# Linear attention batch by batch over all engines, and the output stored in quarters from within the last layer

## The diff under test

Linear attention: keys and queries are worked batch by batch. The projections use six PSUM banks for q and v, with two tiles to a bank, so that VectorE takes maxima and copies v in pairs. ScalarE has an Exp on a spare column ahead of the copies, and its order of work is keys before queries, by batch; the copies of the turned q stand behind all exponentials. GpSimd scales the exponentials of q by their inverse sums before they are turned; bo goes into the product of context and Wo, since the scaled rows sum to one. Context, its copy, the product and its scaling go by batch. The residual xn is added by TensorE, as a product of xnT with the identity into the same PSUM bank, and the second norm reads PSUM by batch, with ScalarE and GpSimd taking part for the first two batches. TensorE has twelve idle products at the start of the block.

Last layer: it is given the output, and stores each batch of x from its own DMA queue: the first three while the next chunk runs, the last at the end. The block behind it is dropped. Elsewhere helpers of the norm only take other arguments. Parts of the diff, of linear attention first:

```diff
+    PAIRS = TPB // 2
+    BY_ACT = 2
...
+        QV_BANKS = [(4, 5), (0, 1), (2, 3), (4, 5)]
+        def qv_bank(t):
+            b, i = t // TPB, t % TPB // 2
+            return k.bank[QV_BANKS[b][i]][:, t % 2 * 2 * D:(t % 2 + 1) * 2 * D]
...
         @block.gpsimd
@@ -1082,113 +1099,249 @@
             k.clear_past()
             pool.wait_ge(loaded_w, 112)
             pool.wait_ge(norm.xn_ready, NT)
-            pool.tensor_tensor(xb[:], k.xn[:], bcast(bov[:, 0:1], (0, NT), (1, D)), ALU.add).then_inc(pool_order, 1)
-            pool.tensor_tensor(k.x[:], k.x[:], bcast(bet[:, 0:1], (0, NT), (1, D)), ALU.add).then_inc(pool_order, 1)
+            pool.tensor_tensor(k.x[:], k.x[:], bcast(bet[:, 0:1], (0, NT), (1, D)), ALU.add).then_inc(bet_added, 1)
+            for b in range(B):
+                pool.wait_ge(rq_ready, b + 1)
+                for t in range(b * TPB, (b + 1) * TPB):
+                    last = pool.tensor_scalar(qn[:, t, :], qe[:, t, :], rq[:, t:t + 1], 1.0, ALU.mult, ALU.mult)
+                last.then_inc(q_scaled, 1)
+            for b in range(BY_ACT):
+                tiles = slice(b * TPB, (b + 1) * TPB)
+                pool.wait_ge(r_ready, b + 1)
+                pool.tensor_tensor(r[:, tiles, :], r[:, tiles, :], bcast(gam[:, 0:1], (0, TPB), (1, D)), ALU.mult).then_inc(r_scaled, 1)
...
+            def exp_q(b):
+                for t in range(b * TPB, (b + 1) * TPB):
+                    act.wait_ge(qmax_ready, t // 2 + 1)
+                    act.wait_ge(v_ready, t // 2 + 1)
+                    act.activation(qe[:, t, :], qv_bank(t)[:, 0:D], ACT.Exp, bias=nqmax[:, t:t + 1], accum_out=qsum[:, t:t + 1]).then_inc(qe_ready, 1)
...
+            def copy_q(b):
                 act.wait_ge(q_turned, b + 1)
-                act.activation(qeT[:, b, :], k.bank[2 + b % 2][:], ACT.Copy).then_inc(qT_copied, 1)
-            norm2.scalar_sqrt(act)
+                act.activation(qnT[:, b, :], k.bank[2 * (b == 2)][:], ACT.Copy).then_inc(qT_copied, 1)
+            norm.scalar_sqrt(act)
+            act.activation(table[:], k.eps[:], ACT.Exp)
+            norm.copy_batch(act, 0)
+            norm.copy_batch(act, 1)
+            exp_k(0)
+            exp_q(0)
+            norm.copy_batch(act, 2)
+            norm.copy_batch(act, 3)
+            for b in range(1, B):
+                exp_k(b)
+                exp_q(b)
+            for b in range(B):
+                copy_q(b)
+            for b in range(B):
+                tiles = slice(b * TPB, (b + 1) * TPB)
+                act.wait_ge(norm2.var_ready, b + 1)
+                act.activation(norm2.std[:, tiles], norm2.vare[:, tiles], ACT.Sqrt).then_inc(norm2.std_ready, 1)
+                if 0 < b <= BY_ACT:
+                    act.wait_ge(rstd2_ready, b)
+                    for t in range((b - 1) * TPB, b * TPB):
+                        last = act.activation(r[:, t, :], k.bank[b - 1][:, t % TPB * D:(t % TPB + 1) * D], ACT.Identity, bias=moved[:, t:t + 1], scale=norm2.rstd[:, t:t + 1])
+                    last.then_inc(r_ready, 1)
...
+            def maxima(b):
                 dve.wait_ge(k_done, b + 1)
                 dve.tensor_reduce(nkmax[:, b:b + 1], k.bank[6 + b % 2][:], AX_X, ALU.max, negate=True).then_inc(kmax_ready, 1)
-            for b in range(B):
+                for i in range(PAIRS):
+                    t = b * TPB + 2 * i
+                    pair = k.bank[QV_BANKS[b][i]][:].rearrange("p (a d) -> p a d", d=2 * D)
+                    dve.wait_ge(qv_done, b * PAIRS + i + 1)
+                    dve.tensor_reduce(nqmax[:, t:t + 2], pair[:, :, 0:D], AX_X, ALU.max, negate=True).then_inc(qmax_ready, 1)
+                    dve.tensor_copy(v[:, t:t + 2, :], pair[:, :, D:2 * D]).then_inc(v_ready, 1)
+            def inverse_q(b):
+                dve.wait_ge(qe_ready, (b + 1) * TPB)
+                dve.reciprocal(rq[:, b * TPB:(b + 1) * TPB], qsum[:, b * TPB:(b + 1) * TPB]).then_inc(rq_ready, 1)
+            def copy_ke(b):
...
+            maxima(0)
+            maxima(1)
+            inverse_q(0)
+            maxima(2)
+            inverse_q(1)
+            maxima(3)
+            copy_ke(0)
+            inverse_q(2)
+            copy_ke(1)
+            inverse_q(3)
...
+            link(dve.tensor_scalar(rk[:], rk[:], float(D) ** -0.5, None, ALU.mult))
...
+            def copy_ctx(b):
+                dve.wait_ge(ctx_done, b + 1)
+                dve.tensor_copy(ctxT[:, b, :], k.bank[6 + b % 2][:, b * D:(b + 1) * D]).then_inc(ctx_copied, 1)
+            def scale_cw(b):
+                dve.wait_ge(cw_done, b + 1)
+                dve.scalar_tensor_tensor(cw[:, b, :], k.bank[4 + b % 2][:, b * D:(b + 1) * D], rk[:, b:b + 1], bov[:], ALU.mult, ALU.add).then_inc(cw_ready, 1)
+            copy_ctx(0)
+            for b in range(1, B):
+                copy_ctx(b)
+                scale_cw(b - 1)
+            scale_cw(B - 1)
...
+            def statistics(b):
+                dve.wait_ge(out_done, b + 1)
+                norm2.batch_statistics(dve, link, b, k.bank[b][:].rearrange("p (j d) -> p j d", d=D))
+                tiles = slice(b * TPB, (b + 1) * TPB)
+                dve.tensor_scalar(norm2.vare[:, tiles], norm2.mv[:, tiles, 1], LN_EPS, None, ALU.add).then_inc(norm2.var_ready, 1)
+            def inverse(b):
+                tiles = slice(b * TPB, (b + 1) * TPB)
+                dve.wait_ge(norm2.std_ready, b + 1)
+                link(dve.reciprocal(norm2.rstd[:, tiles], norm2.std[:, tiles]))
+                if b < BY_ACT:
+                    dve.scalar_tensor_tensor(moved[:, tiles], norm2.mv[:, tiles, 0], -1.0, norm2.rstd[:, tiles], ALU.mult, ALU.mult).then_inc(rstd2_ready, 1)
+            def add(b):
+                tiles = slice(b * TPB, (b + 1) * TPB)
+                dve.wait_ge(r_scaled, b + 1)
+                dve.tensor_tensor(k.x[:, tiles, :], k.x[:, tiles, :], r[:, tiles, :], ALU.add)
+            def centre(b):
+                for t in range(b * TPB, (b + 1) * TPB):
+                    last = dve.scalar_tensor_tensor(r[:, t, :], k.bank[b][:, t % TPB * D:(t % TPB + 1) * D], norm2.mv[:, t, 0:1], gam[:], ALU.subtract, ALU.mult)
+                link(last)
+            def add_scaled(b):
+                for t in range(b * TPB, (b + 1) * TPB):
+                    dve.scalar_tensor_tensor(k.x[:, t, :], r[:, t, :], norm2.rstd[:, t:t + 1], k.x[:, t, :], ALU.mult, ALU.add)
+            dve.wait_ge(bet_added, 1)
+            statistics(0)
+            statistics(1)
+            inverse(0)
+            statistics(2)
+            inverse(1)
+            centre(2)
+            statistics(3)
+            add(0)
+            inverse(2)
+            centre(3)
+            inverse(3)
+            add_scaled(2)
+            add_scaled(3)
+            add(1)
...
+            def project(b):
+                pe.wait_ge(norm.xnT_ready, b + 1)
                 if b >= 2:
                     pe.wait_ge(ke_ready, b - 1)
                 pe.matmul(k.bank[6 + b % 2][:], wk[:], k.xnT[:, b * T:(b + 1) * T], start=True, stop=True).then_inc(k_done, 1)
-            for b in range(B):
-                pe.wait_ge(qe_ready, (b + 1) * TPB)
+                if b == 2:
+                    pe.wait_ge(norm.xnT_ready, B)
+                if b == 3:
+                    pe.wait_ge(qe_ready, TPB)
+                    pe.wait_ge(v_ready, PAIRS)
+                for t in range(b * TPB, (b + 1) * TPB):
+                    last = pe.matmul(qv_bank(t), k.xnT[:, t * P:(t + 1) * P], wqv[:], start=True, stop=True)
+                    if t % 2:
```

and TensorE's part of it, and the last layer:

```diff
+                        last.then_inc(qv_done, 1)
+            def turn_q(b):
+                pe.wait_ge(q_scaled, b + 1)
+                if b == 0:
+                    pe.wait_ge(v_ready, PAIRS + 1)
+                    pe.wait_ge(qe_ready, TPB + 2)
+                if b == 1:
+                    pe.wait_ge(qT_copied, 1)
+                if b == 2:
+                    pe.wait_ge(v_ready, 2 * PAIRS + 1)
+                if b == 3:
+                    pe.wait_ge(qT_copied, 2)
+                for j in range(TPB):
+                    last = pe.transpose(k.bank[2 * (b == 2)][:, j * P:(j + 1) * P], qn[:, b * TPB + j, :], k.ident[:])
+                last.then_inc(q_turned, 1)
...
+            def product(b):
+                pe.wait_ge(ctx_copied, b + 1)
+                pe.wait_ge(qe_ready, NT)
                 if b >= 2:
-                    pe.wait_ge(ke_copied, b - 1)
+                    pe.wait_ge(cw_ready, b - 1)
+                pe.matmul(k.bank[4 + b % 2][:, b * D:(b + 1) * D], ctxT[:, b, :], wo[:], start=True, stop=True).then_inc(cw_done, 1)
+            def out(b):
+                pe.wait_ge(cw_ready, b + 1)
+                pe.wait_ge(qT_copied, B)
+                pe.wait_ge(ke_copied, B)
                 for j in range(TPB):
-                    last = pe.transpose(k.bank[b % 2][:, j * P:(j + 1) * P], keT[:, b, j * P:(j + 1) * P], k.ident[:])
-                last.then_inc(ke_turned, 1)
```

(144 more changed lines are left out.)

53 lines of the change are left out of this document (18 added, 35 removed).

## What the kernel has to compute

```python
# x: (4, 512, 128); xn = layernorm(x)
q = softmax(xn @ Wq, axis=-1) * 128 ** -0.5
k = softmax(xn @ Wk, axis=-2)                    # over the 512 tokens of a batch
context = einsum('bld,ble->bde', k, xn @ Wv)
y = einsum('bld,bde->ble', q, context) @ Wo + bo
r = y + xn
x = x + (r - mean(r)) * rsqrt(var(r) + 1e-5) * gamma + beta
```

## Baseline

| what | value |
|---|---|
| time, median of three runs | 1659.55 us |
| the profiled execution: its own time, its span | 1658.08 us, 1656.3 us |
| busy in the span: TensorE, VectorE, ScalarE, GpSimd | 84%, 70%, 47%, 44% |
| mean granted TensorE clock | 0.925 of full speed |
| linear attention, first table load to last addition to x | 503.2 to 566.1 us |
| last addition to x in the last layer | 1649.88 to 1650.57 us |
| issue of the output's DMA, end of the span | 1650.84 us, 1656.3 us |

### One profiled run, no edit

The page is one execution under the profiler, slowest core; times in us unless marked ns, Lnnn a source line. Parts: engine busy times, 40 slices in busy tenths (PEclk is TensorE's granted clock), DMA queues, the critical chain, the costliest instruction groups (busy, mean ns, idle before and its releaser), DMA issues. The chain is left out here.

```text
span 1656.3 us, 26894 instructions
## 1 busy us (share of the span) xinstructions
PE 1395.8 (84%) x9143; PEld 947.9 (57%) x9143; DVE 1157.5 (70%) x2844; ACT 776.1 (47%) x1416; POOL 735.2 (44%) x930
## 2 busy tenths in 40 slices
PE   6899999939996549988799899889997787498998
PEld 4233333327873327863477677667883477376886
DVE  7777777374555774557899897698775744759776
ACT  4477777521224112217877573545555311154554
POOL 6733431017632038610288786056663141016665
PEclk9699999959998769998999999899997899789999
DMA  3215410000000000100111110554530000254544
GB/s 105 76 56 152 149 60 2 12 15 26 27 25 12 26 0 27 38 21 12 29 46 39 39 39 20 211 137 120 136 116 7 0 1 1 73 180 118 138 131 106
DMA packets 79467, 104.78 MB, mean 63 GB/s; under 512 B 25232, under 2 KB 45216, under 8 KB 78816
## 3 DMA queue, kind: packets, MB, share of 16 engines
q1 hardware_dynamic: 79344, 103.24, 21.4%
HBM read 92.81 MB, written 10.39 MB: 62 GB/s over the span
## 5 line engine op out<-in xcount | busy, mean ns | idle before, releaser
L579 DVE CUSTOM_DVE_ANT_1 la_neg<-bank,la_table 128x512 f32<-128x512 f32 x256 | 166.3, 688 | 45.3 <-PE bank L676 44.8
L1763 POOL TENSOR_TENSOR lh_h_low<-lh_hidden,lh_h_high 128x512 fp32r<-128x512 f32 x84 | 111.4, 1329 | 156.9 <-ACT lh_h_high L1796 156.7
L1476 DVE TENSOR_TENSOR_SCAN le_h<-le_keep,bank 128x512 f32<-128x512 f32 x128 | 152.6, 1212 | 24.9 <-issue 14.4
L1763 POOL TENSOR_TENSOR lf_h_low<-lf_hidden,lf_h_high 128x512 fp32r<-128x512 f32 x84 | 111.5, 1329 | 109.0 <-ACT lf_h_high L1796 108.7
L1561 PEld LDWEIGHTS bank<-le_diag,le_dtxT 128*128 128x128 f32 x1024 | 126.2, 192 | 57.1 <-issue 41.3
L1561 PE MATMUL bank<-le_diag,le_dtxT 128*128 128x128 f32 x1024 | 133.0, 278 | 20.7 <-DVE le_h L1476 13.4
L510 ACT ACTIVATE la_probT<-bank 128x512 f32<-128x512 f32 x256 | 135.6, 605 | 12.8 <-PE bank L695 10.6
L1786 ACT ACTIVATE bank<-bank 128x512 f32<-128x512 f32 x144 | 83.7, 581 | 61.9 <-PE bank L1951 60.2
L48 PE MATMUL bank<-ident 128*128 128x512 bf16 x168 | 50.0, 464 | 64.0 <-DVEq L894 40.4
L1409 ACT ACTIVATE le_keep<-le_dt,le_A 128x512 f32<-128x512 f32 x128 | 87.2, 711 | 17.4 <-DVE le_h L1476 17.4
L1319 POOL TENSOR_TENSOR le_hc<-le_h,le_c_row 128x512 f32<-128x512 f32 x64 | 81.6, 1274 | 31.2 <-issue 21.8
(11 more groups left out here) (580 smaller groups left out, 3617.5 us busy)
## 6 DMA issues: line engine op xcount, KB each, us to landing
lf_weight<-lf_scratch SPq DMA_DIRECT2D x128, 128.0 KB, 3.0
lh_weight<-lh_scratch SPq DMA_DIRECT2D x128, 128.0 KB, 3.1
le_c_row<-le_scratch SPq DMA_DIRECT2D x32, 256.0 KB, 3.1
la_table<-la_scratch SPq DMA_DIRECT2D x4, 1792.0 KB, 7.3
lf_weight<-lf_scratch SPq DMA_DIRECT2D x64, 64.0 KB, 2.2
lh_weight<-lh_scratch SPq DMA_DIRECT2D x64, 64.0 KB, 2.2
la_bias_parts<-la_scratch_parts SPq DMA_DIRECT2D x12, 248.0 KB, 6.3
lb_w1s<-in_L_ffn_w_dram SPq DMA_DIRECT2D x8, 256.0 KB, 2.8
```

Source lines behind the costliest of these rows:

```text
L579: dve.tensor_tensor_reduce(out=neg[:, u % 2, :].rearrange("p (c i) -> p c i", i=P), in0=k.bank[u % RING1][:].rearrange("p (c i) -> p c i", ...
L1476: dve.tensor_tensor_scan(h[:, i, :], keep[:, i, :], k.bank[4 + q % 2][:], 0.0, ALU.mult, ALU.add).then_inc(scanned, 1)
L1763: pool.tensor_tensor(h_low[:, u % RING, :], hidden[:, u % RING, :], h_high[:, u % RING, :].bitcast(F32), ALU.subtract)\
```

## A guess before measuring

The prediction had ScalarE pacing linear attention's first stage and VectorE alone filling its tail; 1659.55 less 11 for the layer and 2.6 for the final store gave about 1646 us, range 1640 to 1652.

## Timing with the edit

Faster: a run takes 1.2% less time than it did.

| what | before | after |
|---|---|---|
| time, median | 1658.87 us (4 runs, 1656.73 to 1660.14) | 1638.2 us (4 runs, 1636.4 to 1639.47) |
| ratio, 95% interval | | 0.9882 (0.9857 to 0.9907) |
| the profiled execution's span | 1656.3 us | 1636.9 us |

The account below looks back on a forecast made before the run.

Parts of the forecast that it names:

- a block of its own between two layers: Linear attention, 503.2 to 566.1 us: one block between two other layers, so what it saves, the kernel saves.
- first stage: Linear attention's first q/v product to last key exponential: 22.4 us becomes about 14 at ScalarE's pace, saving 8 to 9.
- tail: Linear attention from first output eviction, 547.5 to 566.1 us, VectorE alone: 18.6 us becomes 13 to 14, saving 5.
- middle stage: Linear attention from last key exponential to first output eviction: 11.6 us grows to 13 to 14, counted as minus 2.
- The output's products, doubled by the residual's: In linear attention's tail: TensorE's 4.2 us doubles to 8.4, with about 5 us remaining after the last product.
- The store of a last quarter: Final store of 5.1 us: last quarter needs about 0.9 us transfer plus fixed 1.5, saving 2.6; other quarters hidden.
- The feared slower way: GpSimd's sixteen q scalings, several times VectorE's time, delay turns and hold up TensorE: 1664 us; slower 0.05.
- the sum: Whole kernel: 1659.55 less 11 for linear attention and 2.6 for the final store, about 1646 us.
- the two mis-sized terms: Linear attention, forecast to gain about 11 us, and the final store, forecast to save 2.6.

## Review

### Why the time fell further than forecast

The forecast held that linear attention is a block of its own between two layers, so that what it saves the kernel saves, that ScalarE would set the pace of its first stage, and that VectorE bounds its tail. The shorter linear attention is the main cause of the outcome: the layer went from 63.8 to 51.6 us in the traces, 12.2 of the 20.7 us, and with the new linear attention alone, the output stored as before, the kernel took 1640.91 us, 17.3 us less than before.

Its steps, one by one. The first stage, projections and exponentials, was to save 8 to 9 us because a ping-pong over two PSUM banks ends; it saved 9.1 (32.7 to 23.6 us), and ScalarE's wait ahead of the query exponentials fell from 7.7 to 2.0 us. From the first product of q and v to the last exponential, for which about 14 us were forecast, it took 14.2 instead of 22.3 (22.4 in the forecast). That the number came out is in part luck: the forecast added up ScalarE's work to the whole 14 us, each exponential with its read-out in full and no wait. In the trace exponentials and read-outs overlap; ScalarE was busy for 10.4 of the 14.2 us and idle for 3.9, waiting for VectorE's maxima and copies, and TensorE's products were busy longer, 12.6 us.

The middle stage was to grow by about 2 us, to 13 or 14, since the copies of q come behind all exponentials and their turns alternate over one bank; it grew by 2.4, to 14.0 us, and the context's products did begin only 5.8 us after the last exponential. But TensorE's clock has a part in it that the forecast did not have, a mean of 0.76 in this stage where it was 1.00: the first sixteen product records of context, most of them at the lower level, took 3.18 us, and the next eight 1.06, so some 1 us of the growth is clock, an estimate from these two rows.

The tail was to take 13 to 14 us instead of 18.6 and took 13.1, VectorE being busy for 12.4 of them. Here two errors cancel. The output's products, doubled by the residual's, were put at 8.4 us, with about 5 us of work behind the last; they took 7.3 us, 2.0 of them ahead of this stage, and 7.8 us remained behind the last, 7.6 of them busy on VectorE. The layer was put at about -11 us and gave -12.2. The store of a last quarter was to save 2.6 us (its own terms, 5.1 - 0.9 - 1.5, give 2.7); from the last addition to x to the end it went from 5.7 to 2.7 us, so 3.0: 2.8 in the landing, 5.1 to 2.3 us, and 0.2 because its issue no longer stands in a block of its own (0.27 us behind the last addition with one, 0.02 without). The feared slower way, GpSimd's scalings of q at several times VectorE's time holding up TensorE, did not come: 372 ns for a tile, where VectorE takes 339 for a tile of xn, and TensorE waited 0.7 us for them in all.

The step that failed is the sum: 1659.55 - 11 - 2.6 gave 1646 us, which took every other layer as unchanged, a term put at nothing without a reason. Measured were 1638.2 us, 7.8 below. Of that, 1.6 us are the two mis-sized terms (13.6 forecast, 15.2 in the traces), 0.7 us is that the median of before came out at 1658.87 us with one more run, and 5.5 us are neither. The two traces show 4.2 us of them in layers with the same arithmetic: the last layer's inside was 5.1 us shorter, the other token layer 2.0, the scan 1.6, while the first attention was 4.7 us longer. The other 1.3 us lie between the medians, 20.7 us apart, and the two profiled executions, 19.4 us apart.

Where the traces show a reason it is TensorE's granted clock. The last layer's first 32.2 us ran at 0.79 before and at 1.00 after: 13.5 us at the lower of the two levels (1.2 and 2.4 GHz) against none, in a stretch in which TensorE was busy for 28.8 and 27.7 us. Over eight traces that layer's length follows this: 208.9 us with 13.5 us at half clock, 205.5 to 206.7 with 7.1, 203.3 with none. The Trainium skill, "TensorE: Matmul & The Clock Gate", section "Part 1: The HAM clock gate (the "warmup" mystery)", says that the clock has these two levels, that TensorE's recent busyness sets which, and that the count of it does not begin anew with a kernel, so that the same kernel differs from run to run. The traces agree in the levels, 0.50 and 1.00 in their short stretches; that the count runs freely fits what follows, and no run here shows it by itself.

How much of the 5.5 us belongs to the change is open. Three findings limit it. First, the gain's interval, 15.4 to 23.7 us, nearly reaches the 15.2 of the changed places: single executions of the kernel before ran from 1652.02 to 1665.51 us over forty later ones. Second, unchanged code moves by as much on its own. The first attention has the same instructions in the kernel before and in that kernel with more idle products at the start of the token layers, and took 328.1 us at a mean clock of 0.96 in one trace and 332.8 at 0.94 in the other, so the 4.7 us there need not come from the change. The old linear attention took 63.8, 64.2 and 65.5 us in three traces, at mean clocks of 0.80, 0.78 and 0.74, and the new one 51.6, 51.6 and 50.0, at 0.81, 0.81 and 0.85: by the pair chosen it saves 12.2 to 15.5 us. Third, something of the 5.5 us recurs: the new linear attention alone gave 17.3 us where its layer shows 12.2, and with spare GpSimd work that lengthened the layer by 14.2 and 8.6 us the total, less that time, was still 1640.2 and 1639.2 us.

What places the half-clock stretches was not found. It is not the time at which the layer begins: at 1437.8 us before and at 1438.3 us with the quarter stores alone its opening ran at 0.79, at 1438.2 us with the more of that spare work at 0.89. Filling the openings of the token layers with idle products on both kernels made their clock equal (0.89) and the distance of the two medians 16.1 us; in that pair's traces linear attention and the end differ by 18.4 us, so by this measure nothing is left beyond them. This points to the clock without proving it, since the old kernel gained only 1.5 us by the filling, where 6 had been expected. The quarter stores are not the reason: alone they left the last layer at 0.79 and 208.9 us.

### What to carry to other kernels

Where a two-bank ping-pong alternates between engines, cost it as the sum of one engine's work plus its measured wait, and ask what is left of the wait with more banks: here 5.7 of 7.7 us of it went, and the stage became 9.1 us shorter. Then check the parts and not only the total: two of the three stages came out right with errors in their parts that cancelled. A store that hides all but its last quarter still pays for that quarter and for a part that does not shrink with the bytes, 2.3 us instead of 5.1. And when a change of 1% shifts everything behind it, compare layer by layer, with the granted clock beside each and over more than one trace, and widen the range for it: layers with the same arithmetic moved by 5 us here.

### What the runs showed of the hardware that was not expected

GpSimd and VectorE can stop each other. With spare work put on GpSimd behind linear attention's last scaling, it ran large products of two SBUF operands while VectorE was to make its last eight additions, which read two SBUF operands each. GpSimd:

```profile
551.91 5.02 POOL L1113 TENSOR_TENSOR lc_qn<-xn,lc_bet 128x2048 f32<-128x2048 f32 x1
556.89 4.54 POOL L1113 TENSOR_TENSOR lc_qe<-xn,lc_bet 128x2048 f32<-128x2048 f32 x1
561.39 4.54 POOL L1113 TENSOR_TENSOR lc_v<-xn,lc_bet 128x2048 f32<-128x2048 f32 x1
565.89 2.57 POOL L1115 TENSOR_TENSOR lc_ke<-xn,lc_bet 128x512 f32<-128x512 f32 x2
```

VectorE's eight additions there (min, median, max ns, first and last start):

```profile
L1234 DVE SCALAR_TENSOR_TENSOR x<-lc_r,lc_rstd,x x8: 339/1344/4577, 554.1 to 569.1; 128x128 f32<-128x128 f32 x8
```

and the same eight in the kernel after the change, with GpSimd idle:

```profile
L1230 DVE SCALAR_TENSOR_TENSOR x<-lc_r,lc_rstd,x x8: 346/346/352, 555.8 to 557.6; 128x128 f32<-128x128 f32 x8
```

346 ns became up to 4577, the length of one of GpSimd's products (4.54 us in the timeline), and the eight took 15.3 us together instead of 2.2. In the other direction, GpSimd's first product took 5.02 us: it began while VectorE still made an addition of two SBUF operands (551.89 to 552.57 us). The Trainium skill, "SBUF — State Buffer", section "SBUF: two separate sides", states that GpSimd, where it reads SBUF, and a VectorE instruction with two SBUF inputs share a pair of ports: whichever starts first holds it for the whole instruction and the other blocks. This trace agrees: the longest wait, 4577 - 346 ns or 4.2 us, is nearly the length of a product. In the kernel after the change GpSimd's two scalings by gamma were over at 553.7 us, before those additions began at 555.8 us, which is why they show nothing of it. One small VectorE instruction ahead of them does, though it reads a single SBUF operand: the last of the four that add the epsilon to a batch's variances took 491 ns, where the other three took some 170, and ended as GpSimd's second scaling did (in the trace with the spare work it was 495 ns, ending likewise):

```profile
L1209 DVE TENSOR_SCALAR lc_vare<-lc_mv x4: 170/170/491, 546.9 to 553.2; 128x4 f32<-128x4 f32 x4
```
